# Overlapping the gating stage with the two attentions around it: its first group during the end of the first, its last group during the start of the second

**Profile.** How to read it: one execution, slowest core, us unless ns; L and a number is a source line. 1 busy time by engine, 2 the same in 40 slices (tenths; PEclk the granted TensorE clock), 3 DMA queues, 4 the chain that set the end, 5 groups by cost and what they waited for, 6 DMA issues and landing times. The chain is left out here.

```text
span 1071.8 us, 26595 instructions
## 1 busy us (share of the span) xinstructions
PE 929.1 (87%) x7176; PEld 706.4 (66%) x7176; DVE 767.5 (72%) x3527; ACT 578.8 (54%) x1234; POOL 668.3 (62%) x1412
## 2 busy tenths in 40 slices
PE   2999999999988997799999999999988329999940
PEld 1777777777755553677787777777776318888830
DVE  3788888888855776467777877788783328888846
ACT  2466666666642342355555566555653117777724
POOL 4466666766651343166768888888886524666665
PEclk9899999999997998599999999999996559999975
DMA  6121112121104333021111121221211177777727
GB/s 187 29 48 34 46 31 51 26 51 26 43 12 168 118 128 128 22 48 26 48 27 54 41 75 39 59 56 38 60 39 34 50 229 236 242 233 250 234 65 210
DMA packets 69196, 94.88 MB, mean 89 GB/s; under 512 B 13560, under 2 KB 42360, under 8 KB 68928
## 3 DMA queue, kind: packets, MB, share of 16 engines
q1 hardware_dynamic: 58864, 79.90, 25.7%
q0 software_dynamic: 4992, 10.30, 2.8%
q10 hardware_dynamic: 5232, 3.42, 1.2%
HBM read 49.22 MB, written 24.77 MB: 69 GB/s over the span
## 5 line engine op out<-in xcount | busy, mean ns | idle before, releaser
L569 ACT ACTIVATE p<-bank 128x512 f32<-128x512 f32 (+2 forms) x384 | 215.5, 566 | 188.9 <-PE bank L409 98.3
L721 DVE CUSTOM_DVE_ANT_0 bank<-bank,causal 128x128 f32<-128x128 f32 (+1 forms) x512 | 169.8, 388 | 57.3 <-PE bank L381 40.3
L721 DVE CUSTOM_DVE_ANT_0 bank<-bank,band 128x160 f32<-128x160 f32 x512 | 156.4, 347 | 73.2 <-PE bank L377 72.0
L953 POOL TENSOR_SCALAR_AFFINE_SELECT p<-p 128x380 f32<-128x380 f32 (+1 forms) x256 | 146.9, 603 | 51.4 <-ACT p L569 50.3
L721 DVE DVE_READ_ACCUMULATOR2_ANT nm<- 128x1 f32 x1024 | 145.7, 142 | 0.0
L1734 POOL DMA_INDIRECT y_rows<-p,later x92 | 100.0, 1087 | 72.2 <-DVE p L1687 50.9
L934 POOL TENSOR_SCALAR_AFFINE_SELECT p<-p 128x256 f32<-128x256 f32 (+1 forms) x192 | 90.7, 484 | 69.6 <-ACT p L569 64.9
L377 PE MATMUL bank<-ks,qs 128*128 128x186 f32 x512 | 117.1, 313 | 4.4 <-DVE nm L729 4.3
L409 PE MATMUL bank<-qs,ks 128*128 128x160 f32 x512 | 101.5, 302 | 0.0
L377 PEld LDWEIGHTS bank<-ks,qs 128*128 128x128 f32 x512 | 80.6, 199 | 30.9 <-issue 18.8
L1627 ACT ACTIVATE p<-bank,wb 128x512 f32<-128x512 f32 x92 | 63.6, 691 | 38.7 <-PE bank L1558 36.8
(11 more groups left out here) (216 smaller groups left out, 2322.9 us busy)
## 6 DMA issues: line engine op xcount, KB each, us to landing
qs<-parts SPq DMA_DIRECT2D x46, 512.0 KB, 5.3
qs<-qf SPq DMA_DIRECT2D x88, 128.0 KB, 2.4
later<-xr SPq DMA_DIRECT2D x23, 260.0 KB, 3.7
qs<-later SPq DMA_DIRECT2D x40, 128.0 KB, 2.4
parts<-xs SPq DMA_DIRECT2D x8, 512.0 KB, 2.8
xs<-x_b SPq DMA_DIRECT2D x16, 256.0 KB, 2.9
p<-in_w SPq DMA_DIRECT2D x12, 256.0 KB, 3.4
xin<-in_x SPq DMA_DIRECT2D x16, 128.0 KB, 2.1
```

The lines of the kernel that those rows point to most:

```text
L569: act.activation(pb[:, :, :].rearrange("p u c -> p (u c)")[:, lo:lo + cols], bank[:, 0:cols], ACT.Exp, scale=SCALE).then_inc(L.exp_done, 1)
L721: return dve.tensor_tensor_reduce(at, at, mask, -1.0, -BIG, ALU.add, ALU.min, nm[:, item:item + 1])
L953: pool.affine_select(out=at, in_=at, compare_op=ALU.is_ge, fill=0.0, base=base, pattern=[[0, 4], [sign, hi - lo]], channel_multiplier=-sig ...
```

**Starting point.**

| what | value |
|---|---|
| time, median of 3 runs (lowest to highest) | 1070.99 us (1069.17 to 1071.86) |
| time of the profiled execution | 1073.57 us |
| its span | 1071.8 us |
| mean granted TensorE clock, share of full speed | 0.918 |
| TensorE matmul busy | 929.1 us, 87% |
| VectorE busy | 767.5 us, 72% |
| ScalarE busy | 578.8 us, 54% |
| GpSimd busy | 668.3 us, 62% |

**Task.**

```python
x = layernorm(x + causal_attention(x))            # 16 heads of 8, rotary positions
x = layernorm(x + mixture(x))                     # "the mixture" below
x = layernorm(x + local_and_global_attention(x))  # window of 65, and 25 global keys
x = layernorm(x + two_of_eight_experts(x))        # hidden width 512

def mixture(x):
    scores = einsum('bsh,eh->bse', x, gate_w)
    onehot = one_hot(argmax(scores, axis=-1), 8)
    expert_out = einsum('bsh,efh->bsef', x, expert_w)
    return x + einsum('bsef,bse->bsf', expert_out, onehot)
```

**Change tried.** The attention functions get an argument `other`, a function that is called at (i, -1, 0) and after each (j, u) of the iterations (after each j on GpSimd and SyncE), and the mixture functions return their pieces instead of running them. The first group's preparation and its steps 0 to 3 are put into iterations 16 and 17 of the first attention; the last group's steps 1 to 7 are put into iteration -1 of the second, and its turning back, residual, statistics and normalisation into iterations 0 and 1. So that these can share PSUM with the attentions, the mixture's banks are given out anew. SyncE starts the loads of weights, which the mixture also splits for the last stage, after the first attention's last value product instead of after its last normalisation. The wait for `zeroed` moves from ahead of iteration -1 to ahead of iteration 1.

```diff
-        T.yb, T.gb = bank[4:6], bank[6:8]
+        T.fm, T.gb, T.yb = [bank[2], bank[3]], [bank[7], bank[6]], [bank[5], bank[4]]
...
-            sp.wait_ge(L0.x_out, NT)
-            mixture_sp(sp, F0, T, V0)
-            attention_sp(sp, L1, T, W1)
+            sp.wait_ge(L0.pv_done, 4 * B)
+            last_stored = mixture_sp(sp, F0, T, V0)
+
+            def beside_second(i, j):
+                if (i, j) == (-1, 2):
+                    last_stored()
+
+            attention_sp(sp, L1, T, W1, other=beside_second)
...
-            attention_pe(pe, L0, T, W0)
-            pe.wait_ge(L0.exp_done, 3 * 4 * B)
-            pe.wait_ge(L0.r_done, B)
-            pe.wait_ge(L0.red_done, 3 * 4 * B)
-            pe.wait_ge(const_in, n_const)
-            pe.wait_ge(once, 11)
-            one_expert_pe(pe, F0, T, V0, x_b, L0.x_out)
-            pe.wait_ge(zeroed, 14)
-            pe.wait_ge(F0.r_done, GROUPS)
-            pe.wait_ge(F0.gt_kept, GROUPS)
-            attention_pe(pe, L1, T, W1)
+            mixture = one_expert_pe(pe, F0, T, V0, x_b, L0.x_out)
+            last = GROUPS - 1
+
+            def beside_first(i, j, u):
+                if (i, j, u) == (B, 3, 0):
+                    pe.wait_ge(L0.red_done, 3 * 4 * B)
+                    pe.wait_ge(const_in, n_const)
+                    pe.wait_ge(once, 11)
+                    mixture.prepare(0, 0, 0)
+                if (i, j, u) == (B, 3, 2):
+                    mixture.prepare(0, 0, 1)
+                if (i, j, u) == (B + 1, 0, 1):
+                    mixture.prepare(0, 0, 2)
+                    pe.wait_ge(L0.exp_done, 3 * 4 * B)
+                    for e in range(2):
+                        spread_gates(pe, F0, T, 0, 0, e)
+                if (i, j, u) == (B + 1, 0, 2):
+                    mixture.step(0, 0)
+                if (i, j, u) == (B + 1, 1, 0):
+                    mixture.step(0, 1)
+                if (i, j, u) == (B + 1, 1, 1):
+                    mixture.step(0, 2)
+                if (i, j, u) == (B + 1, 2, 0):
+                    mixture.step(0, 3)
+
+            def beside_second(i, j, u):
+                if (i, j, u) == (-1, -1, 0):
+                    mixture.step(last, 1)
+                if (i, j, u) == (-1, 0, 0):
+                    mixture.step(last, 2)
+                if (i, j, u) == (-1, 1, 0):
+                    mixture.step(last, 3)
...
+                if (i, j, u) == (-1, 2, 1):
+                    mixture.step(last, 7)
+                if (i, j, u) == (-1, 3, 2):
+                    pe.wait_ge(F0.r_done, last)
+                    pe.wait_ge(F0.gt_kept, GROUPS)
+                if (i, j, u) == (0, 0, 3):
+                    mixture.back(last)
+                if (i, j, u) == (1, -1, 0):
+                    pe.wait_ge(zeroed, 14)
+                    pe.wait_ge(F0.r_done, GROUPS)
+
+            attention_pe(pe, L0, T, W0, beside_first)
+            for e in range(4, E):
+                mixture.step(0, e)
+            for g in range(1, last):
+                for e in range(E):
+                    mixture.step(g, e)
             pe.wait_ge(L0.r_done, B)
-            pe.wait_ge(L0.red_done, 3 * 4 * B)
...
+            pe.wait_ge(L0.on_done, B)
+            mixture.step(last, 0)
+            attention_pe(pe, L1, T, W1, beside_second)
```

VectorE gets the matching pieces: `route(0)` in iteration 16 and multiplications 0 to 4 in iteration 17 of the first attention, multiplications 1 to 7 of the last group in iteration -1 of the second, and residual, statistics and deviation in iteration 0. ScalarE and GpSimd follow in the same way, for example:

```diff
+            def beside_second(i, j, u):
+                if (i, j, u) == (0, -1, 0):
+                    mixture.keep_outputs(last, 1)
+                    mixture.normalise(last - 1)
+                if (i, j, u) == (1, -1, 0):
+                    act.wait_ge(F0.back_done, GROUPS)
+                    act.wait_ge(F0.lo_done, 2 * GROUPS)
+                if (i, j, u) == (1, 0, 3):
+                    mixture.normalise(last)
```

More of the change, by code:

```diff
@@ L40 @@
 XR_ROWS = E * REGION + SPARE * BLOCK
+class Tensors:
+    pass
 class Attention:
@@ L455, in body @@
             round_xt(0, 0)
+        if isinstance(i, int):
+            other(i, -1, 0)
         for j in range(4):
@@ L610, in body @@
                     keep_mx(j)
+                if isinstance(i, int):
+                    other(i, j, u)
             if j < 2 and th.prep:
@@ L1003, in send_some @@
                 send(i - 1, 0, 1)
-        if isinstance(i, int) and i == B + 1 and at_the_end is not None:
-            at_the_end()
+        if isinstance(i, int):
+            other(i, -1)
         for j in range(4):
@@ L1087, in body @@
                 spread_queries()
+            if isinstance(i, int) and other is not None:
+                other(i, j)
     iterations(sp, L.local, body)
@@ L1153, in store_weights, with last_stored @@
                      W.parts[2 * p + h].bitcast(F32)).then_inc(M.w_out[2 * p + h], 16)
[L1155 to L1169, removed]
+    def last_stored():
         for h in range(2):
             store_weights(GROUPS - 1, (GROUPS - 1) % 2, h)
-    groups(prologue, body, epilogue)
+    for g in range(2):
+        for h in range(2):
+            load_weights(g, g, h)
+    sp.dma_start(W.x_rows[E * REGION:XR_ROWS, :], W.pads[E * BLOCK:(E + SPARE) * BLOCK, :]).then_inc(M.spare_in, 16)
+    for g in range(1, GROUPS):
+        for h in range(2):
+            store_weights(g - 1, (g - 1) % 2, h)
+        if has_next(g):
+            for h in range(2):
+                load_weights(g + 1, (g + 1) % 2, h)
+    return last_stored
 def turn_tokens(pe, M, T, g, x_from, x_done):
@@ L1301, in prepare, with back, step @@
             turn_gates(pe, M, T, g)
[L1303 to L1309, removed]
+    def back(g):
         pe.wait_ge(M.yt_kept, g + 1)
         turn_back(pe, M, T, g, T.yt)
[L1313 to L1329, removed]
+    def step(g, e):
+        p = g % 2
+        if e + 2 < E:
+            spread_gates(pe, M, T, g, p, e + 2)
+        elif has_next(g):
+            spread_gates(pe, M, T, g + 1, 1 - p, e + 2 - E)
+        if e == 0:
+            wait(pe, M.yt_kept, g - 1)
+        pe.wait_ge(M.xm_done, E * g + e + 1)
+        pe.matmul(T.yb[p][:, :], W.expert[:, e * D:(e + 1) * D], T.xm[e % 4], start=e == 0,
+                  stop=e == E - 1).then_inc(M.y_done, 1)
+        if e in (0, 1, 4) and has_next(g):
+            prepare(g + 1, 1 - p, (0, 1, 4).index(e))
+        if e == 2 and has_last(g):
+            back(g - 1)
+    work = Tensors()
+    work.prepare, work.step, work.back = prepare, step, back
+    return work
 def one_expert_act(act, M, T, W, x_to):
@@ L1348, in upper_weights @@
         act.copy(W.parts[2 * p + h][:, 0:GT], W.stage[2 * p + h]).then_inc(M.hi_done, 1)
[L1350 to L1365, removed]
+    work = Tensors()
+    work.keep_tokens, work.upper_weights, work.keep_outputs = keep_tokens, upper_weights, keep_outputs
+    work.keep_gates = lambda g, p: keep_gates(act, M, T, g, p)
+    work.normalise = lambda g: normalise_group(act, M, T, g, x_to)
+    return work
 def one_expert_dve(dve, M, T, x_from):
@@ L1373, in route, with step @@
         wait(dve, M.gt_done, g)
-        choose(dve, M, T, T.mi[1][:, 0:G4 * E].rearrange("p (a e) -> p a e", e=E), T.best[:, :],
+        choose(dve, M, T, T.fm[1][:, 0:G4 * E].rearrange("p (a e) -> p a e", e=E), T.best[:, :],
                T.gs[:, :, 0:E], M.steps * g)
[L1377 to L1396, removed]
+    def step(g, e):
+        dve.wait_ge(M.g_done, E * g + e + 1)
+        wait(dve, M.y_done, E * g + e - 3)
+        dve.tensor_tensor(T.xm[e % 4], T.xt4[g % 2][:, :], T.gb[e % 2][:, :], ALU.mult).then_inc(M.xm_done, 1)
+        if e == 3 and has_next(g):
+            route(g + 1)
+        if e == 4 and has_last(g):
+            residual_group(dve, M, T, g - 1, x_from)
+        if e == 5 and has_last(g):
+            statistics_group(dve, M, T, g - 1)
+        if e == 6 and has_last(g):
+            deviation_group(dve, M, T, g - 1)
+    work = Tensors()
+    work.route, work.step = route, step
+    work.residual = lambda g: residual_group(dve, M, T, g, x_from)
+    work.statistics = lambda g: statistics_group(dve, M, T, g)
+    work.deviation = lambda g: deviation_group(dve, M, T, g)
+    return work
 def mixture_pool(pool, M, T, W):
@@ L1406, in lower_weights @@
                            ALU.subtract).then_inc(M.lo_done, 1)
[L1408 to L1414, removed]
+    work = Tensors()
+    work.lower_weights = lower_weights
+    work.inverse_deviation = lambda g: inverse_deviation_group(pool, M, T, g)
+    return work
 WRING, XRING, YRING = 4, 6, 3
@@ new lines, in beside_second @@
+            def beside_second(i, j, u):
[5 more added lines that the diff above has]
+                    mixture.step(last, 3)
+                if (i, j, u) == (-1, 1, 1):
+                    mixture.step(last, 4)
+                if (i, j, u) == (-1, 1, 2):
+                    mixture.step(last, 5)
+                if (i, j, u) == (-1, 2, 0):
+                    mixture.step(last, 6)
+                if (i, j, u) == (-1, 2, 1):
[8 more added lines that the diff above has]
+                    pe.wait_ge(F0.r_done, GROUPS)
```

(78 more changed lines are left out.)

71 lines of the change are left out of this document (43 added, 28 removed).

**Outcome.** Run time went down by 1.5%.

The changed kernel takes 1061.35 us (median of 4 runs, 1059.2 to 1062.89) against 1071.42 us (median of 4, 1069.17 to 1072.51) for the kernel before: 10.1 us less, ratio 0.9852 with a 95% interval of 0.9802 to 0.9901. The forecast was 1040 us with a range of 1030 to 1053, so the direction came as forecast and a third of the size.

A forecast was written before the change was run, and what follows sets the result against it. It took TensorE as nearly always busy inside the stages, but waiting on chains of short operations at a lower clock where the change acts. Savings of 14 + 16 + 3 = 33 us, taken as 31, gave 1040 us, range 1030 to 1053.

The forecast's parts named there:

- a group takes 11.3 us: Mixture: from the first group's output copy (342.8) to the last's (422.1), each group takes 11.3 us.
- First seam: Between first attention and mixture: preparation and four steps fit into TensorE's gaps; first outputs near 329, 14 us less.
- Both of its terms: First attention's end: last projection ends near 323 to 324; then four steps of 1.4 us, first outputs near 329.
- Second seam: Between mixture and second attention: scores start some 6 us behind the last step instead of 21.8, 16 us less.
- Iteration 0: Second attention: 13.8 us at clock 0.50 would run warm and win 5 us, of which moved work takes back 2.
- The rival: Interleaved chains stall: overlap gives only 10 us, lower clock through two mixture groups costs 22.6; 1083.6 us, chance 0.04 slower.
- 2 us off its 33: Whole sum: 33 us cut to 31, because two in-order chains on one engine rarely mesh fully.

**Why the forecast had the direction right and the size three times too large.**

The change laid the mixture's first group under the end of the first attention (the first seam) and its last group under the start of the second attention (the second seam). The main cause of the measured outcome: nearly the whole gain of 10.1 us (1071.4 to 1061.4 us, ratio 0.9852, interval 0.9802 to 0.9901) comes from the second seam, where the second attention's first scores come 13.4 us closer to the output copy of the last group but one (29.9 to 16.5 us). 5.0 us of that were given back in the second attention's iterations 0 and 1, and the overlap at the first seam gave only 2.2 us, because the two chains there hold each other up. With the first seam undone the kernel took 1061.9 us, and with the second seam undone 1072.7 us, where the kernel before took 1073.9 us; the latter is no different from it (ratio 0.9991, 0.9929 to 1.0052).

Point by point:

- That a group takes 11.3 us, with TensorE nearly always busy, held: from one group's copy to the next it is 11.4 us in steady state, and groups 1 to 6 take 69.6 us in every kernel.
- First seam: the preparation and four of the eight steps were to fit into the attention's gaps, the attention's last projection to end near 323 to 324 us, four steps of 1.4 us to follow, and the first outputs to be copied near 329, 14 us earlier. This is the step that failed. The outputs were copied at 338.3; from the turn of the attention's last values (the transpose with which TensorE begins its last batch's output) to that copy it is 24.2 us instead of 26.4, where the forecast meant 12.4 (26.4 less 14). Both of its terms were too small. The projection was to end some 7 us after that turn and ended 12.3 us after it; the rest was to take 5.6 us and took 11.9. The forecast added up TensorE's free time in the window and filled it with work as if any work could go into any gap. The gaps were not filled: TensorE waits for 5.8 us of the 24.2, as for 5.9 of the 26.4 before.
- What the runs showed instead is three things. First, engines issue in order: the attention's last projection ended 7.6 us later than before, counted from the turn of its last values (12.3 instead of 4.7 us), since gates and steps stood ahead of it on TensorE, and VectorE idled 5.4 us for it, the last 3.3 us of them with a multiplication ready behind it. Secondly, VectorE was blocked by GpSimd: a normalisation of 0.6 us took 2.1 us beside five memsets, which it had done in the kernel before too, and the last operation of a group's routing, 0.19 us, took 1.2 us beside a subtraction that the change had moved up. Once the multiplication had been moved ahead, it was the last normalisation that met this subtraction and took 2.5 us. Thirdly, the lower clock came with the waits: 6.8 + 6.8 us at 0.50 within 21 us. With the multiplication moved ahead alone nothing was gained (24.2 us). With the memsets and the subtraction also moved off the chain the stretch fell to 18.6 us and the kernel took 1054.6 us, where the kernel before took 1078.7 (ratio 0.9806, 0.9722 to 0.9891); with small extra matmuls at the waits as well, 17.0 us and 1051.3 us (0.9751, 0.9674 to 0.9828).
- How the 24.2 us divide: TensorE is busy for 18.4 us. In the trace of that last kernel, at full clock, the same matmuls cover 13.8 us, so 4.6 us are what the lower clock adds, and 5.8 us are waits. The last kernel is still 4.6 us above the forecast's 12.4 us. TensorE is busy for 16.87 of its 17.00 us, but 4.7 us of that are the extra matmuls; 3.2 us of the stretch are waits that they cover. The other 1.4 us are as long as one step by the forecast's own average, and one step was miscounted: step 3 stands behind the projection in TensorE's program, so five steps follow it and not four.
- Second seam: 16 us less was forecast, 13.4 us came. This nearly held.
- Iteration 0 was to run at the full clock and win 5 us, of which the added work would take 2: failed, by sign. Iterations 0 and 1 took 44.9 us instead of 39.9, with 20.5 us at the lower clock instead of 14.2. With the first seam undone they took 42.6 us with 13.6 us at the lower clock, so 2.7 of the 5.0 us came without more of the lower clock, with the added work, and 2.3 with another 6.9 us of it. With the second seam undone, and so without the added work, they took 41.6 us with 18.0. That is 1.7 us more than before with 3.8 us more of the lower clock: a part of the loss lies in where the clock fell, which the forecast had left out.
- Even where extra matmuls held the clock at 1.00, iterations 0 and 1 took 40.5 us, and iteration 0 itself 18.4 us instead of 17.8. The forecast took 13.8 us for iteration 0, which is only the stretch of it at the lower clock, and the row for that stretch shows VectorE busy for 10.17 of the 13.8 us: a win of 5 us would have left 8.8 us for them, before any work was added. With the last group's work VectorE is busy for 15.9 of the 18.4 us, 2.4 us more than before. That VectorE is next in line behind the clock is argued from these rows.
- The rival was a loss, 1083.6 us, by stalls and by a lower clock that lasts two groups. The stalls it named are real, but the lower clock ended at 336 us, before the first copy, and never reached groups 1 to 6.
- The forecast took 2 us off its 33 because two in-order chains on one engine rarely mesh fully. That named the right cause at a tenth of its size: the two seams and iterations 0 and 1 give 2.2 + 13.4 - 5.0 = 10.6 us. The spans of the two profiled executions differ by 10.7 us, as 2.3 us less in the first 314 us, where the code is nearly the same, and 2.2 us more behind iteration 1 all but cancel. That the time's 10.1 us comes so close to this sum rests in part on that.

What is left open: the part behind the second attention's last iterations took 309.0 us instead of 307.3 in the profiled executions. It is 308.5 to 309.6 in five of the six experiments too, and 315.4 in the one with the multiplication moved ahead, which has 13 to 20 us more at the lower clock there than the others; no run was made for it. Nor did a run move the memsets alone or the subtraction alone. The traces tell only that without the memsets the turn of the first group's gates starts 1.0 us earlier.

**What to carry to other kernels.**

When two chains are interleaved by hand on engines that issue in order, free time in a window is no measure of what fits: follow each chain piece by piece through every engine, and place a piece only where its input is already there and nothing of the other chain that is ready stands behind it. Look at GpSimd in the same window, even where it is on no chain: moving five memsets and one subtraction, with one multiplication moved ahead, was worth 5.6 us at the first seam, where the whole first overlap had given 2.2. And before counting on a warmer TensorE, add up the busy time of the next engine in that stretch.

**What the runs showed of the hardware.**

- VectorE's `tensor_scalar` from SBUF to SBUF (two of 128x128) takes 0.60 us alone, 2.13 us with GpSimd memsets started 0.08 us before it, and 2.51 us with a GpSimd subtraction (2.49 us) started 0.06 us before it; a `tensor_tensor` with both inputs in SBUF, 0.19 us alone, took 1.22 us beside that subtraction. Apart in time, each took 0.60 and 0.19 us again. The Trainium skill, SBUF — State Buffer, section "Who interferes with whom", says that VectorE and GpSimd share one pair of ports as an exclusive lock, which whoever issues first holds for the whole instruction, and that `tensor_scalar` can enter the modes that take this pair. The rows of the `tensor_scalar` agree: GpSimd started first each time, and it ended with GpSimd's work. The same section says that a VectorE operation with two SBUF inputs contends with a GpSimd operation that reads SBUF and not with one that only writes it. The row of the `tensor_tensor` agrees with the first half; no run here shows the second.
- TensorE's granted clock fell to 0.50 around waits of under 2 us: near 315.5 us, within a wait of 1.82 us that ended at 316.59, and near 329 us, some 0.7 us after a wait of 1.94 us had ended at 328.38. In the kernel before it fell near 316.4 us, behind a wait of 0.90 us until 314.74 and within one of 0.80 us until 316.39. The extra matmuls, 29 around one seam and 47 around the other, kept it at 1.00 through both, with about 0.24 us each (9 of them in 2.17 us). The Trainium skill, TensorE: Matmul & The Clock Gate, Part 1, tells of two levels, 1.2 and 2.4 GHz, and the rows show these two and mixtures within a window.
- Filling a wait is not free: 15 more extra matmuls in iteration -1 went with 2.1 us more from the copy of group 6 to the first scores (19.3 against 17.2 us).
